# High halves of the probabilities made by ScalarE in all slots but the gate's two, low context sums copied from PSUM by VectorE

## The chip, the cores and the metric

The program runs on one core of one Trainium2 chip. The metric is the device time of one execution, in microseconds. Three runs of the kernel before took 1525.63, 1527.33 and 1527.07 us; the median is 1527.07.

## What is computed

Eight sequences of 512 tokens, 512 wide, each token first normalised. On the normalised tokens stand two blocks: a mixture of 32 experts with a shared expert, whose output goes through silu and becomes a gate, and a multi-head attention with 16 heads of 32. The result is x + attention * silu(experts). What the change touches is the attention:

```
q, k, v = split(xn @ Wqkv.T + b)            # 16 heads, 32 wide, 512 tokens
scores  = einsum('bthd,bshd->bhts', q, k) / sqrt(32)
attn    = softmax(scores)
ctx     = einsum('bhts,bshd->bthd', attn, v)
s       = ctx @ out_w.T + out_b
out     = x + s * silu(ffn(xn))
```

## The kernel before

The program has three stages, one behind the other: tokens (normalising, routing, shared expert), experts, attention. The change is in the attention stage, which fills the time from about 640 us to the end.

**Precision.** TensorE takes fp32r operands. To keep fp32 accuracy each operand is held as a high half (the value rounded, by a copy into an fp32r tile) and a low half (value minus high half). The probabilities are such an operand: `probs` (fp32, in SBUF) becomes `p_hi` by a copy and `p_lo` by GpSimd's subtraction (L1505).

**Work and order.** A unit is one head of one sequence: 8 x 16 = 128 units. Four heads make a group, four groups (j = 0 to 3) a sequence or batch entry b. A unit has two slots, pair 0 and pair 1, each for 256 of the 512 key tokens, so a group has eight slots, s = 0 to 7. Every engine has a function `step(b, j)` with the eight slots of a group written out, and `over_groups` (L1116) runs the steps, the middle batches in a hardware loop. Each engine executes its own list strictly in order, and semaphores join them.

In slot s TensorE does (L1618 to L1650): the score product `sc` (L1556); `pv`, the weighting of values for the slot two before (L1567), into bank h % 2; `mx`, the scores of the next group for their maxima (L1545); then a product into one of two banks `aux`: in slots 0, 1, 2 and 7 half an output or half a v product (L1580, L1171), in slots 3 to 6 halves of the next q and k products (L1161). In slots 1 and 5 it also turns maxima (L1534). In sequence b = 0 the output halves do not exist yet, and in the last one the q and k products are missing from j = 2 on, so slots are shorter there.

ScalarE in a slot (L1346 to L1377): first any v_hi, q_hi, k_hi or neg_hi that is due, then the exponential `probs <- sc` (L1288). In pair-0 slots follows `head_out` (L1296) for the unit two before: the logarithm of the denominators (`norm`, L1301), then the copy of the low context sums to `ctx_low` (L1304), both from PSUM tile `pv`. In slot 2 follows `invert`, the exponential of minus the logarithm for the whole group (L1308), in pair-1 slots the copy `p_hi` (L1294), and in slot 3 or 4 `ctx_hi` (L1312), which waits for VectorE's normalise. The slots that `opens` names, 5 and 7 of j = 0, leave their copy to VectorE, because there ScalarE has the gate: `open_gate` (L1328), a table load, a Silu over 128x2048 and a table load back.

VectorE in a slot (L1457 to L1487): first the half product that is due (v_lo, or the output's bias and gate, L1414 and L1418), q_lo or k_lo; in slot 3 `normalise` (L1403, norm times ctx_sum, both in SBUF); in slot 4 or 5 `ctx_lo` (L1407); then the copy `p_hi` of pair-0 slots and of the gate's two (L1391), which waits for the exponential; then the maxima over `mx` (L1428), for which TensorE's next `mx` waits; then `head_out` (L1393), the sum of the high part in PSUM and `ctx_low`.

GpSimd (L1512): `p_lo` in every slot, a result addition (L1510) in slots 1 and 3 of j = 1 and 2, and in slot 2 of j = 3 the issue of an accumulating load into `gate` (L1519).

Buffers that tie these together: `probs`, `p_hi` and `p_lo` have two buffers, one for each pair. The exponential of a slot waits for the p_lo two slots before, the p_hi copy for the pv product two slots before, and `pv` bank h % 2 is free again when the sum of the unit two before is done (`ctx_added`).

Of the kernel before, what the change touches and what calls it, by code (L numbers as in the profile page):

```python
# [965 lines left out]
def attention_stage(nc, keep, mem, ident, low, w_hi, w_lo, xT_hi, xT_lo, qk_bias, v_bias, o_bias, xT, x, acc_rows, out,  # L966
# [80 lines left out]
    def rows(h, part):  # L1047

        part = 2 - part if h % 2 else part
        return slice(part * HD, (part + 1) * HD)  # L1050
# [58 lines left out]
    def opens(s, j):  # L1109

        return j == 0 and s in (5, 7)
# [170 lines left out]
    def scalar(act):  # L1282
        nc.scalar.preload_act_table_set("natural_log_exp_and_others")
        def exponentials(unit, pair):
            act.wait_ge(sc_done, 2 * unit + pair + 1)
            if not isinstance(unit, int) or unit > 0:
                act.wait_ge(plo_done, 2 * unit + pair - 1)
            act.activation(probs[pair][:], sc[:], ACT.Exp, scale=SCALE).then_inc(exp_done, 1)  # L1288

        def high_probs(unit, pair):  # L1290
            act.wait_ge(exp_done, 2 * unit + pair + 1)
            if not isinstance(unit, int) or unit > 0:
                act.wait_ge(pv_done, 2 * unit + pair - 1)
            act.activation(p_hi[pair][:], probs[pair][:], ACT.Copy).then_inc(phi_done[pair], 1)  # L1294

        def head_out(unit, g, g2, h):  # L1296

            act.wait_ge(pv_done, 2 * unit + 2)
            if h == 0 and (not isinstance(g, int) or g > 1):
                act.wait_ge(clo_done, g - 1)  # L1300
            act.activation(norm[g2][h * HD:(h + 1) * HD, :], pv[h % 2][rows(h, 2), :], ACT.Ln  # L1301
                           ).then_inc(log_done, 1)
            act.wait_ge(ctx_added, unit)
            act.activation(ctx_low[:], pv[h % 2][rows(h, 1), :], ACT.Copy).then_inc(low_copied, 1)  # L1304

        def invert(g, g2):
            act.wait_ge(log_done, GH * (g + 1))
            act.activation(norm[g2][:], norm[g2][:], ACT.Exp, scale=-1.0).then_inc(inv_done, 1)  # L1308

        def ctx_high(g, c):  # L1310
            act.wait_ge(nrm_done, g + 1)
            act.activation(ctx_hi[:, c, :], norm[c % 2][:], ACT.Identity, bias=v_bias[:, c:c + 1]  # L1312
                           ).then_inc(chi_done, 1)

        def max_high(pair, bank, ready, g):
            act.wait_ge(aux_done, ready)
            act.wait_ge(neg_stacked[pair], 32 * g)
            act.activation(neg_hi[pair][:], aux[bank][0:2 * TT, 0:P], ACT.Copy).then_inc(max_high_done, 1)

        for s in range(1, TT):  # L1320
            v_high_part(act, s % 2, 3 + s, 0, s)
        max_high(0, 0, 7, 0)
        qk_high(act, 0, 1, 8, 1, 1)
        qk_high(act, 1, 0, 9, 1, 1)
        weights_read(act)
        v_high_part(act, 1, 10, 1, 0)

        def open_gate(b):  # L1328

            act.wait_ge(acc_added, 16 * (b + 1))  # L1330
            act.activation(gate[:], gate[:], ACT.Silu).then_inc(gate_done, 1)
            nc.scalar.preload_act_table_set("natural_log_exp_and_others")

        def step(b, j):
            g = G * b + j
            first = isinstance(b, int) and g == 0

            def values(b2, j2, n):
                if has(b2, j2, f"x{n}") and product(j2, n)[0] == "v":
                    _, _, half, s = product(j2, n)  # L1340
                    if half and not (isinstance(b2, int) and b2 == 0 and j2 == 0):

                        act.wait_ge(pv_done, 2 * (GH * g - 1) + s // 2 + 1)
                    v_high_part(act, BANK[f"x{n}"], made(b2, j2, f"x{n}"), half, s)

            for s in range(2 * GH):  # L1346
                h, pair = divmod(s, 2)
                unit = GH * g + h
                if s == 0 and j > 0:
                    values(*before(b, j), 3)  # L1350
                if 0 < s < 4:
                    values(b, j, s - 1)
                if s == 5 and has(b, j, "q"):
                    qk_high(act, 0, BANK["q"], made(b, j, "q"), g + 2, (j + 2) % G)
                if s == 7 and has(b, j, "k"):
                    qk_high(act, 1, BANK["k"], made(b, j, "k"), g + 2, (j + 2) % G)
                if s == 6 and has(b, j, "max0"):
                    max_high(0, BANK["max0"], made(b, j, "max0"), g + 1)
                exponentials(unit, pair)
                if s == 5 and j == 0 and has(b, 1, "x0"):  # L1360
                    open_gate(b - 1)
                if pair == 0 and (h >= 2 or not first):
                    head_out(unit - 2, g if h >= 2 else g - 1, (j if h >= 2 else j + 1) % 2, (h - 2) % GH)
                if s == 0 and j == 0 and not first:
                    values(*before(b, j), 3)
                if s == 2 and not first:
                    invert(g - 1, (j + 1) % 2)
                if pair == 1 and not opens(s, j):
                    high_probs(unit, 1)
                if s == 1:  # L1370
                    max_high(1, BANK["max1"], made(b, j, "max1"), g)
                if s == 3 and j == 2:
                    if has(b, j, "x2"):
                        act.wait_ge(aux_done, made(b, j, "x2"))
                    ctx_high(g - 2, 0)
                if s == (4 if j == 2 else 3) and j != 1 and not first:
                    ctx_high(g - 1, (j - 1) % G)  # L1377

        over_groups(act, step)
        head_out(UNITS - 2, G * B - 1, 1, 2)  # L1380
        head_out(UNITS - 1, G * B - 1, 1, 3)
        invert(G * B - 1, 1)
        ctx_high(G * B - 1, G - 1)
        open_gate(B - 1)

    def vector(dve):
        def high_probs(unit, pair):
            dve.wait_ge(exp_done, 2 * unit + pair + 1)
            if not isinstance(unit, int) or unit > 0:
                dve.wait_ge(pv_done, 2 * unit + pair - 1)  # L1390
            dve.tensor_copy(p_hi[pair][:], probs[pair][:]).then_inc(phi_done[pair], 1)  # L1391

        def head_out(unit, g, h):  # L1393
            dve.wait_ge(low_copied, unit + 1)
            if h == 0:
                dve.wait_ge(nrm_done, g)
            dve.tensor_tensor(ctx_sum[h * HD:(h + 1) * HD, :], pv[h % 2][rows(h, 0), :], ctx_low[:], ALU.add
                              ).then_inc(ctx_added, 1)
# [44 lines left out]
        def step(b, j):  # L1443
# [13 lines left out]
            for s in range(2 * GH):  # L1457
                h, pair = divmod(s, 2)
                unit = GH * g + h
                if s == 6 and has(b, j, "max0"):  # L1460
                    max_low(0, BANK["max0"], g + 1)
                if s == 0 and j > 0:
                    half_product(*before(b, j), 3)
                if 0 < s < 4:
                    half_product(b, j, s - 1)
                if s == 5 and has(b, j, "q"):
                    qk_low(dve, 0, BANK["q"], g + 2, (j + 2) % G)
                if s == 7 and has(b, j, "k"):
                    qk_low(dve, 1, BANK["k"], g + 2, (j + 2) % G)
                if s == 3 and not first:  # L1470
                    normalise(g - 1, (j + 1) % 2)
                if s == 4 and j == 2:
                    ctx_low_part(g - 2, 0)
                if s == (5 if j == 2 else 4) and j != 1 and not first:
                    ctx_low_part(g - 1, (j - 1) % G)
                if pair == 0 or opens(s, j):
                    high_probs(unit, pair)
                if s == 0:
                    maxima(g, GH - 1, 1)
                elif follows(b, j, 1):  # L1480
                    maxima(g + 1, (s - 1) // 2, (s + 1) % 2)
                if s == 0 and j == 0 and not first:
                    half_product(*before(b, j), 3)
                if pair == 0 and (h >= 2 or not first):
                    head_out(unit - 2, g if h >= 2 else g - 1, (h - 2) % GH)
                if s == 1:
                    max_low(1, BANK["max1"], g)  # L1487

        over_groups(dve, step)
        head_out(UNITS - 2, G * B - 1, 2)  # L1490
        head_out(UNITS - 1, G * B - 1, 3)
        normalise(G * B - 1, 1)
        ctx_low_part(G * B - 1, G - 1)
        for tt, at in enumerate(last_out):
# [341 lines left out]
```

## Time and profile before

| | |
|---|---|
| median of three runs | 1527.07 us |
| the profiled execution | 1525.51 us |
| its span, first to last instruction | 1523.8 us |
| mean granted TensorE clock | 0.987 |
| TensorE busy | 1442.3 us (95%) |
| VectorE busy | 1028.6 us (68%) |
| ScalarE busy | 936.2 us (61%) |
| GpSimd busy | 977.1 us (64%) |

The shares are over the whole span with its three stages. Times of instructions below come from the profiled execution. In rows, PE is TensorE, PEld its weight loads, DVE VectorE, ACT ScalarE, POOL GpSimd, SP SyncE, and SPq its DMA queue; L1288 is line 1288 of the kernel. `<-` joins output and input, or a waiting instruction and what released it.

### The profile page before, as it was taken

Reading aid. Unit: us, or ns where it says so; the run is one execution under the profiler, and the core shown is the slowest. Engines: PE = TensorE matmul, PEld = TensorE weight load, DVE = VectorE, ACT = ScalarE, POOL = GpSimd, SP = SyncE. Lnnn points to the kernel's source line nnn. Section 1 sums busy time; section 2 is a strip of 40 time slices with the busy share of each in tenths; the row PEclk is TensorE's granted clock in tenths of the full one; section 3 lists DMA queues with packets and bytes.
Section 4 is the critical chain, followed back from the end, with each engine's and each line's share of the span. In section 5 each row is a group of like instructions: output and inputs, shape, how many; then the busy total and the mean of one; then the engine's idle time right before and its main releaser. Section 6 shows DMA issues by size and latency. Waiting matters only on the chain.

```text
span 1523.8 us, 23337 instructions
## 1 busy us (share of the span) xinstructions
PE 1442.3 (95%) x7524; PEld 1158.6 (76%) x7524; DVE 1028.6 (68%) x1674; ACT 936.2 (61%) x1281; POOL 977.1 (64%) x590
## 2 busy tenths in 40 slices
PE   3999999998999999899999999999999999999986
PEld 2777777777888888766777777777778778778764
DVE  6776666532343222588788788888788887887784
ACT  3433333323555444377867877878778778778775
POOL 1444444444665764477688688687787687787775
PEclk9999999998999999999999999999999999999998
DMA  8244444627999996436446356346337347256243
GB/s 285 106 164 166 166 165 165 263 74 243 341 328 319 272 280 157 81 58 165 80 115 154 67 140 148 67 119 149 73 111 169 59 122 161 49 147 136 59 149 83
DMA packets 106365, 234.60 MB, mean 154 GB/s; under 512 B 19632, under 2 KB 20656, under 8 KB 101952
## 3 DMA queue, kind: packets, MB, share of 16 engines
q1 hardware_dynamic: 87344, 203.29, 45.2%
q0 software_dynamic: 18960, 30.52, 10.1%
q8 instruction: 35, 0.57, 0.2%
q14 instruction: 26, 0.21, 0.1%
HBM read 120.98 MB, written 61.97 MB: 120 GB/s over the span
## 4 chain that ended last, share of the span: by engine, by line
PE 78%; DVE 9%; issue 5%; ACT 3%; DMA 2%; POOL 1%; SPq 0%; DVEq 0%; POOLq 0%; ACTq 0%
PE pv L1567 11%; PE gu L617 11%; PE aux L1161 9%; PE gup L906 9%; PE mx L1545 6%; PE sc L1556 6%; PE yp L921 6%; PE aux L1171 6%; PE tp L647 5%; PE aux L1580 4%; DVE neg_max L1428 3%; PE tpe L894 2%; DVE p_hi L1391 2%; ACT probs L1288 2%; PE lgT L577 1%
## 5 line engine op out<-in xcount | busy, mean ns | idle before, releaser
L1505 POOL TENSOR_TENSOR p_lo<-probs,p_hi 128x1024 fp32r<-128x1024 f32 x256 | 619.6, 2421 | 215.0 <-DVE p_hi L1391 137.1
L1288 ACT ACTIVATE probs<-sc 128x1024 f32<-128x1024 f32 x256 | 262.1, 1024 | 112.9 <-PE sc L1556 107.9
L1428 DVE TENSOR_REDUCE neg_max<-mx 128x2 f32<-128x1024 f32 x256 | 311.3, 1216 | 11.1 <-PE mx L1545 9.2
L1567 PE MATMUL pv<-p_hi,v_cols 128*96 128x512 f32 x512 | 204.0, 398 | 4.4 <-POOL p_lo L1505 4.2
L1567 PE MATMUL pv<-p_lo,v_cols 128*96 128x512 f32 x512 | 202.6, 396 | 0.0
L1391 DVE CAST p_hi<-probs 128x1024 fp32r<-128x1024 f32 x144 | 131.3, 911 | 92.0 <-ACT probs L1288 85.1
L1545 PE MATMUL mx<-k_stack,q_stack 96*128 96x512 f32 x512 | 165.7, 405 | 16.4 <-DVE neg_max L1428 15.6
L1556 PE MATMUL sc<-q_stack,k_stack 98*128 98x512 f32 x512 | 166.4, 406 | 8.1 <-ACT probs L1288 6.2
L275 POOL DMA_INDIRECT slot_table<-entry,slot_no x128 | 127.8, 999 | 43.7 <-issue 43.7
L788 POOL DMA_INDIRECT acc_rows<-ys,tokens x64 | 94.8, 1482 | 89.4 <-ACT ys L852 65.1
L906 PEld LDWEIGHTS gup<-xt,raw_gu 128*128 128x128 f32 x1024 | 144.5, 198 | 5.6 <-issue 2.2
L906 PE MATMUL gup<-xt,raw_gu 128*128 128x160 f32 x1024 | 146.3, 301 | 1.8 <-ACT xt L817 1.8
L1545 PEld LDWEIGHTS mx<-k_stack,q_stack 96*128 96x128 f32 x512 | 93.3, 190 | 57.1 <-DVE neg_max L1428 29.1
L1294 ACT ACTIVATE p_hi<-probs 128x1024 fp32r<-128x1024 f32 x112 | 118.8, 1060 | 4.6 <-PE pv L1567 1.1
L1567 PEld LDWEIGHTS pv<-p_hi,v_cols 128*96 128x96 f32 x512 | 82.9, 162 | 39.2 <-POOL p_lo L1505 10.0
L1567 PEld LDWEIGHTS pv<-p_lo,v_cols 128*96 128x96 f32 x512 | 83.6, 163 | 35.7
L1556 PEld LDWEIGHTS sc<-q_stack,k_stack 98*128 98x128 f32 x512 | 85.9, 191 | 26.1 <-ACT probs L1288 9.4
L617 PE MATMUL gu<-xT_hi,sw_hi 128*128 128x512 f32 x256 | 103.6, 405 | 0.0
L617 PE MATMUL gu<-xT_lo,sw_hi 128*128 128x512 f32 x256 | 102.1, 399 | 0.0
L617 PE MATMUL gu<-xT_hi,sw_lo 128*128 128x512 f32 x256 | 102.1, 399 | 0.0
L1161 PE MATMUL aux<-xT_hi,w_hi 128*128 128x512 f32 x256 | 101.3, 396 | 0.4 <-DMA xT_lo<-xT 0.4
L1161 PE MATMUL aux<-xT_lo,w_hi 128*128 128x512 f32 x256 | 101.6, 397 | 0.0
(196 smaller groups left out, 3072.7 us busy)
## 6 DMA issues: line engine op xcount, KB each, us to landing
raw_gu<-in_W_gate_dram SPq DMA_DIRECT2D x32, 512.0 KB, 5.3
raw_gu<-in_W_up_dram SPq DMA_DIRECT2D x32, 512.0 KB, 8.2
raw_dn<-in_W_down_dram SPq DMA_DIRECT2D x32, 512.0 KB, 9.0
q_stack<-q_hi SPq DMA_DIRECT2D x128, 128.0 KB, 3.2
k_stack<-k_hi SPq DMA_DIRECT2D x128, 128.0 KB, 3.2
xT_hi<-xT SPq DMA_DIRECT2D x9, 1024.0 KB, 4.9
xT_lo<-xT SPq DMA_DIRECT2D x9, 1024.0 KB, 8.8
xin<-in_x_dram SPq DMA_DIRECT2D x8, 1024.0 KB, 8.3
```

What stands on the lines that cost most here:

```text
L275: pool.indirect_dma_start(out=table, out_offset=bass.IndirectOffsetOnAxis(ap=slot_no[:, j:j + 1], axis=0), in_=entry[:, t, k, :], in_offse ...
L617: last = pe.matmul(gu[mt % 2][:, j, :], w[:, k, at:at + P], xt[:, k, :], start=(k == 0 and q == 0), stop=(k == KT - 1 and q == 2))
L906: last = pe.matmul(gup[e % 2][:, it, j * CAP:(j + 1) * CAP], raw_gu[e % NW][:, j, k, at], xt[e % 2][:, k, :], start=(k == 0), stop=(k == K ...
L1161: last = pe.matmul(aux[bank][:], w[:, k, cols], xt[:, k, :], start=(k == 0 and q == 0), stop=(k == KT - 1 and q == 2))
L1288: act.activation(probs[pair][:], sc[:], ACT.Exp, scale=SCALE).then_inc(exp_done, 1)
L1294: act.activation(p_hi[pair][:], probs[pair][:], ACT.Copy).then_inc(phi_done[pair], 1)
L1391: dve.tensor_copy(p_hi[pair][:], probs[pair][:]).then_inc(phi_done[pair], 1)
L1428: dve.tensor_reduce(neg_max[h // 2][:, h % 2, 2 * tp:2 * tp + 2], mx[:], AX.X, ALU.max, negate=True).then_inc(mx_read, 1)
L1505: pool.tensor_tensor(p_lo[pair][:], probs[pair][:], p_hi[pair][:].bitcast(F32), ALU.subtract).then_inc(plo_done, 1)
L1545: last = pe.matmul(mx[:, n, :], stack[0][g2][0:K3, h, at], stack[1][g2][0:K3, h, :], start=True, stop=True)
L1556: last = pe.matmul(sc[:, n, :], stack[1][g2][:, h, at], stack[0][g2][:, h, :], start=True, stop=True)
L1567: last = pe.matmul(pv[h % 2][0:VW, :], v_cols[c // 2][:, 2 * pair + n, (c % 2) * 2 + h // 2, first:first + 3, :] .rearrange("p b d -> p (b ...
```

## The change

`head_out` of ScalarE keeps only the logarithm. The copy of the low context sums becomes an instruction of VectorE, `head_low`, placed in every pair-0 slot ahead of the maxima; VectorE's `head_out`, behind the maxima, now also waits for the logarithm, since its semaphore `ctx_added` frees the PSUM bank that both read. The high halves of the probabilities are made by ScalarE in pair-0 slots as well, behind the logarithm and, in slot 2, the inversion; VectorE makes those of slots 5 and 7 of j = 0 alone. Behind the last group the copies and sums of the last two units alternate.

```diff
--- before.py
+++ after.py
@@ -1300,8 +1300,6 @@
                 act.wait_ge(clo_done, g - 1)
             act.activation(norm[g2][h * HD:(h + 1) * HD, :], pv[h % 2][rows(h, 2), :], ACT.Ln
                            ).then_inc(log_done, 1)
-            act.wait_ge(ctx_added, unit)
-            act.activation(ctx_low[:], pv[h % 2][rows(h, 1), :], ACT.Copy).then_inc(low_copied, 1)
 
         def invert(g, g2):
             act.wait_ge(log_done, GH * (g + 1))
@@ -1365,8 +1363,8 @@
                     values(*before(b, j), 3)
                 if s == 2 and not first:
                     invert(g - 1, (j + 1) % 2)
-                if pair == 1 and not opens(s, j):
-                    high_probs(unit, 1)
+                if not opens(s, j):
+                    high_probs(unit, pair)
                 if s == 1:
                     max_high(1, BANK["max1"], made(b, j, "max1"), g)
                 if s == 3 and j == 2:
@@ -1390,7 +1388,13 @@
                 dve.wait_ge(pv_done, 2 * unit + pair - 1)
             dve.tensor_copy(p_hi[pair][:], probs[pair][:]).then_inc(phi_done[pair], 1)
 
+        def head_low(unit, h):
+            dve.wait_ge(pv_done, 2 * unit + 2)
+            dve.wait_ge(ctx_added, unit)
+            dve.tensor_copy(ctx_low[:], pv[h % 2][rows(h, 1), :]).then_inc(low_copied, 1)
+
         def head_out(unit, g, h):
+            dve.wait_ge(log_done, unit + 1)
             dve.wait_ge(low_copied, unit + 1)
             if h == 0:
                 dve.wait_ge(nrm_done, g)
@@ -1473,8 +1477,10 @@
                     ctx_low_part(g - 2, 0)
                 if s == (5 if j == 2 else 4) and j != 1 and not first:
                     ctx_low_part(g - 1, (j - 1) % G)
-                if pair == 0 or opens(s, j):
+                if opens(s, j):
                     high_probs(unit, pair)
+                if pair == 0 and (h >= 2 or not first):
+                    head_low(unit - 2, (h - 2) % GH)
                 if s == 0:
                     maxima(g, GH - 1, 1)
                 elif follows(b, j, 1):
@@ -1487,8 +1493,9 @@
                     max_low(1, BANK["max1"], g)
 
         over_groups(dve, step)
-        head_out(UNITS - 2, G * B - 1, 2)
-        head_out(UNITS - 1, G * B - 1, 3)
+        for h in (2, 3):
+            head_low(UNITS - GH + h, h)
+            head_out(UNITS - GH + h, G * B - 1, h)
         normalise(G * B - 1, 1)
         ctx_low_part(G * B - 1, G - 1)
         for tt, at in enumerate(last_out):
```

## Rows read from the trace of the kernel before

**Rows 1.** Windows, 1000 to 1100 us: busy us (instructions) by engine, clock, DMA
```profile
1000.00:1100.00 100.00, 97.67 (x502) 77.49 (x501) 81.55 (x102) 78.61 (x105) 76.46 (x34) 1.00 0.50 120
```

**Rows 2.** Source view, L1270: durations in ns, first and last start in us
```profile
L1270 SPq DMA_DIRECT2D xT_hi<-xT x8: 338/349/586, 685.3 to 1453.2; - x8
```

**Rows 3.** Waits, 700 to 1500 us: us in total, times, longest
```profile
PEld mx L1545 <- DVE neg_max L1428: 22.7, 34, 2.9
```

**Rows 4.** Groups, 640 to 1524 us: busy us, mean ns, idle before, releasers
```profile
L1391 DVE CAST p_hi<-probs 128x1024 fp32r<-128x1024 f32 x143 | 130.6, 913 | 91.5 <-ACT probs L1288 84.7 <-PE pv L1567 6.7
...
L1294 ACT ACTIVATE p_hi<-probs 128x1024 fp32r<-128x1024 f32 x112 | 118.8, 1060 | 4.6 <-PE pv L1567 1.1
...
L1397 DVE TENSOR_TENSOR ctx_sum<-pv,ctx_low 32x512 f32<-32x512 f32 x128 | 87.3, 682 | 8.9 <-ACT ctx_low L1304 5.9
```

**Rows 5.** Timeline, slots 2 to 5 of a group j=3: start us, us, engine, line
```profile
1047.92 1.03 ACT L1288 ACTIVATE probs<-sc 128x1024 f32<-128x1024 f32 x1 [0.16 <-PE sc L1556]
...
1048.97 0.59 ACT L1301 ACTIVATE norm<-pv 32x512 f32<-32x512 f32 x1
...
1049.07 0.70 DVE L1391 CAST p_hi<-probs 128x1024 fp32r<-128x1024 f32 x1 [0.85 <-ACT probs L1288]
...
1049.59 0.59 ACT L1304 ACTIVATE ctx_low<-pv 32x512 f32<-32x512 f32 x1
...
1049.85 2.41 POOL L1505 TENSOR_TENSOR p_lo<-probs,p_hi 128x1024 fp32r<-128x1024 f32 x1 [0.82 <-DVE p_hi L1391]
...
1050.08 0.62 ACT L1308 ACTIVATE norm<-norm 128x512 f32<-128x512 f32 x1
...
1051.99 0.81 DVE L1403 TENSOR_TENSOR norm<-norm,ctx_sum 128x512 f32<-128x512 f32 x1
...
1052.19 1.27 POOL L1519 DMA_DIRECT2D gate<-acc_rows  x1
...
1053.34 2.56 POOL L1505 TENSOR_TENSOR p_lo<-probs,p_hi 128x1024 fp32r<-128x1024 f32 x1
...
1053.89 2.56 DVE L1407 SCALAR_TENSOR_TENSOR ctx_lo<-norm,v_bias,ctx_hi 128x512 fp32r<-128x512 f32 x1
...
1055.10 0.63 PE L1545 MATMUL mx<-k_stack,q_stack 96*128 96x512 f32 x2
...
1058.36 0.62 PE L1545 MATMUL mx<-k_stack,q_stack 96*128 96x512 f32 x2
```

**Rows 6.** Timeline, a ScalarE copy and the p_lo behind it
```profile
1058.93 1.06 ACT L1294 ACTIVATE p_hi<-probs 128x1024 fp32r<-128x1024 f32 x1
...
1060.07 2.40 POOL L1505 TENSOR_TENSOR p_lo<-probs,p_hi 128x1024 fp32r<-128x1024 f32 x1 [0.52 <-ACT p_hi L1294]
```

**Rows 7.** Timeline, last batch, slots 2 to 4 of j=2
```profile
1459.70 1.03 ACT L1288 ACTIVATE probs<-sc 128x1024 f32<-128x1024 f32 x1 [1.27 <-PE sc L1556]
...
1465.17 2.39 POOL L1505 TENSOR_TENSOR p_lo<-probs,p_hi 128x1024 fp32r<-128x1024 f32 x1 [0.16 <-ACT p_hi L1294]
...
1465.23 2.88 DVE L1403 TENSOR_TENSOR norm<-norm,ctx_sum 128x512 f32<-128x512 f32 x1
...
1468.03 1.21 DVE L1428 TENSOR_REDUCE neg_max<-mx 128x2 f32<-128x1024 f32 x1
```

**Rows 8.** Timeline, slots 4 and 5 of a group j=2
```profile
1030.63 1.21 DVE L1428 TENSOR_REDUCE neg_max<-mx 128x2 f32<-128x1024 f32 x1
...
1031.90 0.73 PE L1545 MATMUL mx<-k_stack,q_stack 96*128 96x512 f32 x2 [0.99 <-DVE neg_max L1428]
```

**Rows 9.** Timeline, the gate's slots, 1084 to 1102 us
```profile
1084.52 1.02 ACT L1288 ACTIVATE probs<-sc 128x1024 f32<-128x1024 f32 x1
...
1090.26 1.00 ACT L1288 ACTIVATE probs<-sc 128x1024 f32<-128x1024 f32 x1
...
1094.62 0.68 DVE L1391 CAST p_hi<-probs 128x1024 fp32r<-128x1024 f32 x1
...
1101.10 0.27 PE L1534 MATMUL aux<-ident,neg_max 128*8 128x128 f32 x1 [0.52 <-DVE gate L1418]
```

## The prediction

> **What bounds the kernel now.** I read the windows first. In a stretch of steady attention TensorE is busy 97.67 us of 100, VectorE 81.55, ScalarE 78.61, GpSimd 76.46, at a full granted clock [rows 1]. So TensorE sets the pace, and moving load between the others matters only where TensorE waits for them. The load of xT is issued once per sequence, eight times from 685.3 to 1453.2 [rows 2]: a period of 32 slots takes 767.9/7 = 109.7 us. The waits say what TensorE lost between 700 and 1500: most of it, 22.7 us in 34 waits, is the mx product waiting for VectorE's maxima [rows 3]. That makes VectorE look like the engine to relieve, and the change relieves it.
>
> I call a slot T when its sc product starts. From the timeline an unhindered slot is 3.26 us (mx product to mx product, 1055.10 to 1058.36, [rows 5]), and its mx product starts 1.40 us after T.
>
> **What the change moves.** The groups give durations [rows 4]. Of 256 high-half copies, 144 are VectorE's (mean 913 ns) and 112 ScalarE's (1060 ns). After the change VectorE keeps the 16 of the gate's slots. ScalarE gains 128 x 1.06 = 136 us and loses 128 low-context copies of 0.59 [rows 5] = 76 us: net +60 us of work. VectorE loses 128 x 0.91 = 117 us and gains 128 copies of 32x512 from PSUM. No such copy is in the trace. Bounds: the sum of the same shape from the same PSUM tile takes 682 ns [rows 4]; the 1024-wide copy from SBUF takes 0.70 us [rows 5], so half of it would be 0.35. I take 0.65, near the row that reads the same PSUM tile, and keep 0.35 to 0.72 for the range; at 0.35 the stalls of j=3 and of the gate below are each 0.3 us shorter, 14 x 0.3 = 4 us in all. The Trainium skill's page "VectorE: DVE Perf Modes", section "Why PSUM operands drop a tier", says that an fp32 operand in PSUM holds VectorE to its basic rate, which speaks for the long end; by it the sum stands, by the 1024-wide row it would be those 4 us less. ScalarE's load per full group of eight slots becomes some 24 of 26 us: the exponential of the third slot, the logarithm, the inversion and the copy together still end before TensorE needs the next exponential, since that has 3.26 - 0.67 - 1.05 = 1.5 us of slack. No DMA moves; SP's queue only sees its sources (q_lo, k_lo, neg_lo) earlier or later. The waits added are short: VectorE's sum waits for the logarithm, which ends 1.65 us after the exponential's start, before the maxima ahead of the sum are over; ScalarE's copy waits for the pv product of two slots before, which ends about when its exponential does, and behind it the next exponential is queued. What is late next is GpSimd's p_lo.
>
> So the load is covered. The price lies in **when** the copy comes. On VectorE a pair-0 copy starts right behind the exponential. On ScalarE it stands behind the logarithm, and in slot 2 behind the inversion too.
>
> **The place that decides: slots 2 to 5 of each group**, worked on the group of [rows 5].
> - Slot 2 now: exponential at 1047.92, copy on VectorE at 1049.07, GpSimd's p_lo at 1049.85, over at 1052.26.
> - Slot 2 after: logarithm +1.05, inversion +0.61 (logarithm to its follower), copy +0.55 (follower to inversion is 0.49; between 0.49 and 0.64), then 1.14 from the copy's start to GpSimd's start [rows 6]: p_lo starts at 1051.27 and ends at 1053.67, 1.4 us later than now.
> - VectorE's normalise (two SBUF inputs) is ready at about 1051.9, behind v_lo. Now it starts as p_lo ends. How such an instruction fares against a running p_lo shows in two places: norm started at 1465.23 during a p_lo of 1465.17 to 1467.56 and took 2.88 us; ctx_lo started at 1053.89 during a p_lo ending at 1055.90 and took 2.56 [rows 5, 7]. Both end 0.55 us after the p_lo: they are stopped until GpSimd is done. After the change normalise meets a p_lo already running and ends at 1053.67 + 0.55 = 1054.22.
> - The maxima then start at 1054.14, and the mx product follows 1.27 us after their start (1030.63 to 1031.90, [rows 8]), at 1055.41 instead of 1055.10. With some 0.1 us for a TensorE that has to restart: 0.4 us lost. This happens in the full groups j=1 and j=3; in j=0 it is swallowed by the gate's wait, in j=2 it meets a stall that exists already.
> - In j=3 GpSimd also issues its accumulating load behind that p_lo, and its next p_lo ends 3.64 us after the first (1052.26 to 1055.90), so now at 1057.31. ctx_lo is caught by it and ends at 1057.86. Now the new copy comes, 0.65, and the maxima start at 1058.53, mx at 1059.80, while it was wanted at 1058.36 + 0.4 = 1058.76. Another 1.04 + 0.1 lost. Sum for j=3: 1.54 us.
>
> **The gate (j=0).** Slot 5's exponential started at 1084.52, then table load, Silu, table load, and slot 6's exponential at 1090.26 [rows 9]. After: ScalarE reaches slot 5 0.3 us later (its copies of slots 2 and 4, and ctx_hi waiting for the late normalise). Slot 6's exponential is then at 1090.54, and by the same steps (1.05, 0.55, 1.14) its p_lo starts at 1093.28 and ends at 1095.67. The copy of slot 7 stays on VectorE. It started at 1094.62 [rows 9]; now it is caught by that p_lo until 1096.22, and the maxima behind it come 0.9 us later. Against this stands that mx of slot 7 no longer waits for maxima behind a copy (0.45), and that TensorE waits at the turn anyway, at 1101.10 [rows 9]. Carried through slot by slot, that turn comes at 1101.65: 0.55 us lost per gate.
>
> **j=2.** Here TensorE waits now for maxima stuck behind ctx_lo and a copy stopped by GpSimd: mx at 1031.90 [rows 8], over 1.1 us late. Without the copy these maxima come 0.6 us earlier. But ScalarE then has logarithm, copy, ctx_hi, q_hi ahead of slot 5's exponential (1032.3), and the second ctx_lo is caught by a p_lo until 1034.1, so mx of slot 6 starts at 1035.3 as before. Gain given back: I take +0.1.
>
> **The two ends.** In the last batch the q and k products are missing, slots are short, and GpSimd's chain sets the pace: copy on VectorE stopped by the p_lo of the other pair, then p_lo. Taken off VectorE this shortens each pair of slots by some 0.15, and the maxima at 1468.03 [rows 7] come at 1459.70 + 6.2 = 1465.9. Most of that 2.1 is given back at the next p_lo. Behind the last head the inversion no longer waits for the low copy, 0.6. I take -2.4 for the last batch and -1.3 for the first, where short slots stand too. Ends between 0 and -6.
>
> **Sum.** j=3: 7 x 1.54 = +10.8. Gate: 7 x 0.55 = +3.9. j=1: 7 x 0.35 = +2.5. j=2: 6 x 0.1 = +0.6. Ends -3.7. Together +14 us. The profiled execution took 1525.5 us (span 1523.8), so 1539.6; it lies 1.6 below the median of the runs, 1527.1, which gives 1541.
>
> **Rivals.**
> - **Relief** (faster). The maxima no longer stand behind a copy that waits for an exponential, and the p_lo arrives late without catching anything that matters. All of the 22.7 us go: 1527.1 - 22.7 = 1504. With a part of the catches, about 1517. For it: [rows 3]. Against: it needs normalise to start before p_lo of slot 2, and v_lo ahead of it ends too late by 0.6 us. It decides if normalise is not stopped in slot 3. 0.24.
> - **Even.** The catches are half as dear (7 us), the ends give 4 to 6: 1527 +- 3. 0.10.
> - **ScalarE becomes the bound.** If the exponentials of slots 3 to 5 slip past their 1.5 us and the gate's wait grows by another 1.5 us a batch, 10 us come on top: 1551. Against it: ScalarE is idle 21 us of 100 [rows 1] and gains some 7. 0.12.
> - **The low copy is stopped as well.** If it ran like the SBUF copy it would be held by the p_lo of the slot before, about 1 us in every pair-0 slot; most slots have 1.4 us of slack at mx, so it costs about 0.3 in the slots that are already late: 1545. The sum that reads the same tile, 682 ns on the mean of 128 [rows 4], speaks against. 0.04. The Trainium skill's page "SBUF — State Buffer", section "Who interferes with whom", says that a VectorE instruction with at most one SBUF input and outside the two-port modes does not contend with GpSimd; no run here shows it for this copy.
> - My forecast: 0.50.
>
> **Numbers.** A measurement of this kernel tells a change from none at about 0.2%, 3 us. Slower is forecast, ScalarE-bound, stopped copy: 0.66. Same 0.10, faster 0.24. The range runs from inside the relief case, 1515, to the ScalarE-bound one, 1551.
>
> **What would show it.** Right: normalise takes about 2 us or more in most groups, ctx_lo of j=3 ends with a p_lo near 3.9 us after the slot's sc, the batch period is near 111.7, waits of mx for the maxima sit in slots 4 and 5 of j=3, the low copy takes 0.6 to 0.7. Wrong: a period under 109.7, normalise at 0.7 to 0.8 us, or exponentials that start late for ScalarE's own queue rather than for sc.

## The result, and the profile after

The changed kernel takes 1540.29 us (median of four executions, 1539.21 to 1541.63) against 1526.35 for the kernel before beside it: a ratio of 1.0094 [1.0079, 1.0108], slower by 14 us. The profiled execution took 1541.63 us, its span is 1539.3, 15.5 more than before, at a mean granted clock of 0.988 (0.987 before), so the clock does not explain the difference as a whole; in the last batch it moves, as told below. The kernel before, run again beside each batch of experiments, took 1525.45 to 1526.94 us.

Windows of the kernel after, 1000 to 1100 us (columns as in [rows 1]):

```profile
1000.00:1100.00 100.00, 97.65 (x491) 76.28 (x489) 84.10 (x100) 82.62 (x103) 76.38 (x34) 1.00 0.48 115
```

ScalarE rose by 4 us in 100. VectorE, which lost 128 long copies for 128 short ones, rose too, by 2.6. The groups of 640 to 1540 us say why:

```profile
L1294 ACT ACTIVATE p_hi<-probs 128x1024 fp32r<-128x1024 f32 x239 | 252.3, 1056 | 6.5 <-PE pv L1574 1.4
...
L1394 DVE COPY ctx_low<-pv 32x512 f32<-32x512 f32 x128 | 87.3, 682 | 8.9 <-PE pv L1574 4.9
...
L1407 DVE TENSOR_TENSOR norm<-norm,ctx_sum 128x512 f32<-128x512 f32 x32 | 70.4, 2200 | 0.4
```

The low copy takes 682 ns on the mean of 128, as the sum of [rows 4] does. Normalise takes 2200 ns; its row of before had 28.0 us in 32, a mean of 874. It does the same work and is 42 us "busier", since an instruction that is stopped counts as busy. The waits of 700 to 1520 us:

```profile
PEld mx L1552 <- DVE neg_max L1432: 44.1, 68, 1.5
...
PE mx L1552 <- DVE neg_max L1432: 13.2, 23, 1.4
```

The wait that the change seems to aim at has doubled, from 22.7 us in 34 [rows 3] to 44.1 in 68 for the weight load (PEld); the matmul's own wait (PE) went from 10.8 in 15 to 13.2 in 23. The issues of xT run from 685.5 to 1468.7, eight times (source view of L1270), so a sequence takes 783.2/7 = 111.9 us, for 109.7 before. The timeline of slots 2 to 5 of the group that answers to [rows 5]:

```profile
1054.93 1.03 ACT L1288 ACTIVATE probs<-sc 128x1024 f32<-128x1024 f32 x1 [0.16 <-PE sc L1563]
...
1055.98 0.59 ACT L1301 ACTIVATE norm<-pv 32x512 f32<-32x512 f32 x1
1056.60 0.63 ACT L1306 ACTIVATE norm<-norm 128x512 f32<-128x512 f32 x1
1057.14 1.04 ACT L1294 ACTIVATE p_hi<-probs 128x1024 fp32r<-128x1024 f32 x1
1058.26 2.40 POOL L1512 TENSOR_TENSOR p_lo<-probs,p_hi 128x1024 fp32r<-128x1024 f32 x1 [2.21 <-ACT p_hi L1294]
...
1058.82 2.39 DVE L1407 TENSOR_TENSOR norm<-norm,ctx_sum 128x512 f32<-128x512 f32 x1
...
1060.60 1.28 POOL L1526 DMA_DIRECT2D gate<-acc_rows  x1
...
1061.13 1.21 DVE L1432 TENSOR_REDUCE neg_max<-mx 128x2 f32<-128x1024 f32 x1
1061.42 2.89 POOL L1512 TENSOR_TENSOR p_lo<-probs,p_hi 128x1024 fp32r<-128x1024 f32 x1
1062.27 2.60 DVE L1411 SCALAR_TENSOR_TENSOR ctx_lo<-norm,v_bias,ctx_hi 128x512 fp32r<-128x512 f32 x1
1062.39 0.73 PE L1552 MATMUL mx<-k_stack,q_stack 96*128 96x512 f32 x2
...
1064.90 0.68 DVE L1394 COPY ctx_low<-pv 32x512 f32<-32x512 f32 x1
1065.61 1.22 DVE L1432 TENSOR_REDUCE neg_max<-mx 128x2 f32<-128x1024 f32 x1
...
1066.89 0.73 PE L1552 MATMUL mx<-k_stack,q_stack 96*128 96x512 f32 x2 [0.97 <-DVE neg_max L1432]
```

Read it from p_lo: it starts 3.33 us after the exponential (1.93 before), because logarithm and inversion stand ahead of the high half. Normalise arrives 0.56 later, is stopped, and ends at 1061.21, 0.55 behind p_lo's end of 1060.66. The load's issue pushes the next p_lo to 1061.42, ctx_lo is stopped in its turn, and low copy and maxima follow: mx to mx is 4.50 us where [rows 5] have 3.26.

**Slot by slot.** From the 256 starts of `sc` in the timeline of each kernel I took the length of every slot, sc to sc, and its mean over the six middle sequences (us; the last column is the group):

```
before      s0   s1   s2   s3   s4   s5   s6   s7
  j=0     3.29 3.65 3.29 3.27 3.25 3.29 4.40 3.93   28.36
  j=1     3.30 4.08 3.29 3.27 3.25 3.29 3.34 3.30   27.12
  j=2     3.30 3.62 3.28 3.31 3.38 4.54 3.33 3.29   28.04
  j=3     3.29 3.41 3.29 3.24 3.25 3.27 3.32 3.29   26.35
after
  j=0     3.29 3.41 3.29 3.27 3.60 3.69 4.00 3.39   27.92
  j=1     4.46 3.90 3.29 3.27 3.60 3.30 3.35 3.30   28.47
  j=2     3.30 3.41 3.28 3.27 3.63 3.66 3.80 3.29   27.63
  j=3     3.29 3.41 3.28 3.25 3.63 4.51 3.32 3.29   27.99
```

A sequence grew from 109.87 to 112.01 us. An unhindered slot is 3.25 to 3.4; everything above is a wait of TensorE. Slot 4 lost 0.35 to 0.38 in j = 0, 1 and 3; slot 5 of j = 3 lost 1.24; the gate's delay moved from slots 6 and 7 of j = 0 into slot 0 of j = 1. Against that, slot 1 **gained** 0.18 to 0.24 in three groups, and j = 2 spread its one stall over three slots.

The gate in the timeline of after; the rows answer to [rows 9]:

```profile
1093.27 1.02 ACT L1288 ACTIVATE probs<-sc 128x1024 f32<-128x1024 f32 x1
...
1099.00 1.00 ACT L1288 ACTIVATE probs<-sc 128x1024 f32<-128x1024 f32 x1
...
1101.77 2.41 POOL L1512 TENSOR_TENSOR p_lo<-probs,p_hi 128x1024 fp32r<-128x1024 f32 x1 [3.47 <-ACT p_hi L1294]
...
1103.22 1.51 DVE L1389 CAST p_hi<-probs 128x1024 fp32r<-128x1024 f32 x1 [0.17 <-ACT probs L1288]
...
1110.27 0.27 PE L1541 MATMUL aux<-ident,neg_max 128*8 128x128 f32 x1 [0.31 <-DVE gate L1422]
```

VectorE's copy of slot 7 arrives 1.45 us into a p_lo and ends at 1104.73, 0.55 behind it. From the exponential of slot 5 to the turn it is now 17.00 us, for 1101.10 - 1084.52 = 16.58.

### The profile page after: what moved, and what is told of

It reads as the page before. It is cut to its first block and busy times, and to the rows that moved or that the text cites. A ratio compares the mean times of both kernels' runs of the same rounds, so it can differ in the third digit from the quotient of the medians.

```text
span 1539.3 us, 23603 instructions
## 1 busy us (share of the span) xinstructions
PE 1451.5 (94%) x7524; PEld 1155.3 (75%) x7524; DVE 1062.5 (69%) x1674; ACT 982.5 (64%) x1281; POOL 980.5 (64%) x590
## 5 line engine op out<-in xcount | busy, mean ns | idle before, releaser
L1512 POOL TENSOR_TENSOR p_lo<-probs,p_hi 128x1024 fp32r<-128x1024 f32 x256 | 628.4, 2463 | 227.3 <-ACT p_hi L1294 214.3
L1294 ACT ACTIVATE p_hi<-probs 128x1024 fp32r<-128x1024 f32 x240 | 253.4, 1056 | 6.5 <-PE pv L1574 1.4
L1552 PE MATMUL mx<-k_stack,q_stack 96*128 96x512 f32 x512 | 168.8, 411 | 21.7 <-DVE neg_max L1432 16.9
L1161 PE MATMUL aux<-xT_hi,w_lo 128*128 128x512 f32 x256 | 101.1, 395 | 0.0
```

What stands on the lines that cost most here:

```text
L1161: last = pe.matmul(aux[bank][:], w[:, k, cols], xt[:, k, :], start=(k == 0 and q == 0), stop=(k == KT - 1 and q == 2))
L1512: pool.tensor_tensor(p_lo[pair][:], probs[pair][:], p_hi[pair][:].bitcast(F32), ALU.subtract).then_inc(plo_done, 1)
L1552: last = pe.matmul(mx[:, n, :], stack[0][g2][0:K3, h, at], stack[1][g2][0:K3, h, :], start=True, stop=True)
```

## The experiments

**Theory:** the high half of slot 2 comes too late, p_lo then stops normalise, and in j = 3 everything behind it. **Rivals:** the added load of ScalarE does it, or the low copy on VectorE, or the load's issue on GpSimd by itself. Edits are against the changed kernel unless said otherwise. Ratios are to the kernel before.

**1. The same work, the high half first.** ScalarE makes the high half ahead of logarithm and inversion.

```diff
+                if not opens(s, j):
+                    high_probs(unit, pair)
                 if pair == 0 and (h >= 2 or not first):
...
                     invert(g - 1, (j + 1) % 2)
-                if not opens(s, j):
-                    high_probs(unit, pair)
```

> The changed kernel, but ScalarE makes the high half right behind the exponential, ahead of the logarithm and the inversion; the work of every engine stays the same. Lateness theory: p_lo of slot 2 starts 2.2 us after that slot's exponential instead of 3.35, normalise ends 1.15 us earlier and TensorE's waits for the maxima in slots 4 and 5 mostly go: 1527 us, between 1520 and 1531, period of a sequence near 110. Load rival (ScalarE simply has too much to do): the same load, so 1538 to 1542. Copy rival (the low copy on VectorE is what costs): 1538 to 1542.

Measured: 1517.03 us, 0.9936 [0.9919, 0.9953]. 23 us less than the changed kernel with the same instructions, so order and not load is what costs. It came 3 us under the expected range. Its timeline:

```profile
1046.41 1.03 ACT L1288 ACTIVATE probs<-sc 128x1024 f32<-128x1024 f32 x1 [0.16 <-PE sc L1563]
...
1047.47 1.06 ACT L1294 ACTIVATE p_hi<-probs 128x1024 fp32r<-128x1024 f32 x1
...
1048.61 2.40 POOL L1512 TENSOR_TENSOR p_lo<-probs,p_hi 128x1024 fp32r<-128x1024 f32 x1 [1.08 <-ACT p_hi L1294]
...
1050.46 1.10 DVE L1407 TENSOR_TENSOR norm<-norm,ctx_sum 128x512 f32<-128x512 f32 x1
...
1055.14 2.38 POOL L1512 TENSOR_TENSOR p_lo<-probs,p_hi 128x1024 fp32r<-128x1024 f32 x1 [0.48 <-ACT p_hi L1294]
1055.25 0.68 DVE L1394 COPY ctx_low<-pv 32x512 f32<-32x512 f32 x1
```

p_lo starts 2.20 us after the exponential instead of 3.33, and normalise meets only its last half microsecond (1.10 instead of 2.39). The last two rows also show a low copy that starts 0.11 into a p_lo and still takes 0.68: the copy is not stopped. In the changed kernel at least 71 of the 128 low copies start while a p_lo runs, and all 128 take 681 to 683 ns. In the Trainium skill, page "SBUF — State Buffer", section "Who interferes with whom", a VectorE instruction with at most one SBUF input, outside the modes that use two ports, does not contend with GpSimd; the low copy, which reads PSUM, agrees with that by these numbers.

**2. The same, in slot 2 alone** (`if s == 2` for the early place, `and s != 2` at the late one).

> The changed kernel, but in slot 2 alone ScalarE makes the high half ahead of the logarithm and the inversion; slots 0, 4 and 6 stay. If slot 2 decides: normalise near 1.1 us, slot 4's 0.35 us goes in four groups and slot 5 of j=3 falls from 4.5 to about 3.8 us, 2.1 us in each of 7 sequences: 1523 to 1528, the rest to the 1517 of the copy first everywhere lies at the gate and in the short slots. If slot 2 is no more than the other slots: about 1534.

Measured: 1520.69 us, 0.9956 [0.9942, 0.9970]. It came 2 us under the expected range. Slot 2 alone carries 20 of the 23 us. Slot 4 is back at 3.25 in j = 0, 1 and 3, slot 5 of j = 3 falls from 4.51 to 3.80.

**3. VectorE makes the high half of slot 2** (`opens` also holds for s == 2).

> The changed kernel, but in slot 2 of every group VectorE makes the high half again, as before the change: 31 of the 128 moved copies go back. Lateness theory: slot 2 is the place that decides, so normalise is back at about 0.8 us and groups j=1 and j=3 lose their stalls: 1524 to 1530. Load rival: a quarter of the load goes back, so a quarter of the 14 us: 1536 to 1538. Copy rival: 1538 to 1542.

Measured: 1549.92 us, 1.0155 [1.0138, 1.0172]. A miss of 20 us and more. In j = 3 the theory held (26.57 a group), but j = 1 went to 30.54, with 3.85 and 5.11 in slots 3 and 4, and j = 2 to 28.84. Slots 2 to 4 of j = 1 in its timeline:

```profile
1117.69 1.28 DVE L1389 CAST p_hi<-probs 128x1024 fp32r<-128x1024 f32 x1 [0.79 <-ACT probs L1288]
...
1119.01 0.68 DVE L1394 COPY ctx_low<-pv 32x512 f32<-32x512 f32 x1
...
1121.00 0.73 PE L1552 MATMUL mx<-k_stack,q_stack 96*128 96x512 f32 x2 [0.34 <-DVE neg_max L1432]
...
1121.96 2.40 POOL L1512 TENSOR_TENSOR p_lo<-probs,p_hi 128x1024 fp32r<-128x1024 f32 x1 [0.52 <-ACT p_hi L1294]
1122.51 2.40 DVE L1407 TENSOR_TENSOR norm<-norm,ctx_sum 128x512 f32<-128x512 f32 x1
...
1126.10 0.73 PE L1552 MATMUL mx<-k_stack,q_stack 96*128 96x512 f32 x2 [1.58 <-DVE neg_max L1432]
```

Copy (1.28 us, itself stopped by a p_lo; about 0.7 when nothing stops it) and low copy together stand ahead of the maxima, mx is late, and normalise now comes so late that the **next** p_lo, of slot 3, stops it. Normalise has a window between two p_lo, and it can be missed on either side.

**4. Only the high halves move** (against the kernel before); the low copy stays on ScalarE, between logarithm and inversion.

> Only the high halves are moved to ScalarE; the low copy stays there too, between logarithm and inversion. Lateness theory: p_lo of slot 2 comes another 0.6 us later than in the changed kernel, normalise ends that much later, about 0.6 us more is lost in each of four groups: 1550 to 1560. Copy rival: VectorE is free of the low copy, so faster than the changed kernel, near 1526. Load rival: ScalarE has 76 us more than in the changed kernel, slower than it as well, 1555 and more, with exponentials that start late in all slots.

Measured: 1558.58 us, 1.0216 [1.0198, 1.0234]. Both the lateness theory and the load rival had named this time, so the time alone decides nothing between them. The slots do: the load rival wanted late exponentials in all slots, but slots 0 to 3 keep their 3.24 to 3.45 us in every group, except slot 0 of j = 1 behind the gate. What grew is slot 4, 3.96 to 4.12 in all four groups, with slots 5 to 7 behind it in some; normalise's mean is 2222 ns. The later the high half, the dearer.

**5. Only the low copy moves** (against the kernel before; `head_low` ahead of the maxima, behind VectorE's high half).

> Only the low copy is moved to VectorE; the high halves stay where they were before the change. The copy takes 0.68 us ahead of the maxima of each pair-0 slot, where VectorE also has the high half. Lateness theory: normalise and p_lo stay as before, the copy adds to the stalls that exist (j=2 slot 4, gate) and makes one in j=3 slot 4: about 2 us per sequence, 1535 to 1543. If the low copy cost nothing by itself: 1526.

Measured: 1584.77 us, 1.0388 [1.0366, 1.0411]. A miss of 40 us. The expectation counted 0.68 us in slots that were late already. But slot 1 grew in every group (4.44, 4.92, 4.43, 4.11), slot 4 of j = 2 to 5.95 and slot 7 of j = 0 to 4.77. Its waits between 700 and 1520 us:

```profile
POOL p_lo L1512 <- DVE p_hi L1389: 144.3, 119, 7.0
...
PEld mx L1552 <- DVE neg_max L1432: 64.7, 109, 2.5
```

The two halves of the change cost 32 and 58 us alone and 14 together: they are not additive, since each alone leaves one engine with both copies ahead of what the next one waits for. Of the 58 a part may be TensorE's granted clock, which was 0.980 to 0.982 in these runs and 0.987 to 0.989 in those of the kernel before; that part was not separated.

**6. The low copy behind the maxima.**

```diff
-                if pair == 0 and (h >= 2 or not first):
-                    head_low(unit - 2, (h - 2) % GH)
...
                 if pair == 0 and (h >= 2 or not first):
+                    head_low(unit - 2, (h - 2) % GH)
                     head_out(unit - 2, g if h >= 2 else g - 1, (h - 2) % GH)
```

> The changed kernel with VectorE's low copy behind the maxima instead of ahead of them; nothing else. The place of the copy: where VectorE is late (slots 4 of j=2 and j=3, slots 7 and 0 around the gate) the maxima come 0.7 us sooner, so j=3 keeps the half microsecond behind slot 3 and loses about 0.7 of its 1.6: two or three places of 0.5 to 0.7 in each of 7 sequences, 1528 to 1533. If only the late high half mattered: 1538 to 1542.

Measured: 1548.38 us, 1.0148 [1.0131, 1.0165]. Slot 5 of j = 3 fell from 4.51 to 3.92 as expected; slot 1 rose from 3.41 to 3.94 (j = 0), 3.97 (j = 2) and 3.62 (j = 3). Slots 0 and 1 of a j = 2 group in its timeline:

```profile
1023.33 1.23 DVE L1432 TENSOR_REDUCE neg_max<-mx 128x2 f32<-128x1024 f32 x1 [0.99 <-PE mx L1551]
...
1024.58 0.68 DVE L1394 COPY ctx_low<-pv 32x512 f32<-32x512 f32 x1
...
1025.37 0.68 DVE L1401 TENSOR_TENSOR ctx_sum<-pv,ctx_low 32x512 f32<-32x512 f32 x1
...
1026.42 0.42 DVE L1422 TENSOR_TENSOR gate<-aux,gate 128x256 f32<-128x256 f32 x1
...
1026.98 0.27 PE L1540 MATMUL aux<-ident,neg_max 128*8 128x128 f32 x1 [0.39 <-DVE gate L1422]
```

Two thirds of a microsecond that used to pass while VectorE waited for mx now stand between the maxima and the half product, for which the turn of slot 1 waits: it comes 2.44 us behind its sc (1024.54). The same group of the kernel before, read the same way, explains the gain in slot 1 that I had not foreseen. There the high half stands ahead of the maxima:

```profile
1014.34 0.73 DVE L1391 CAST p_hi<-probs 128x1024 fp32r<-128x1024 f32 x1 [0.80 <-ACT probs L1288]
...
1014.99 1.21 DVE L1428 TENSOR_REDUCE neg_max<-mx 128x2 f32<-128x1024 f32 x1
...
1017.29 0.42 DVE L1418 TENSOR_TENSOR gate<-aux,gate 128x256 f32<-128x256 f32 x1
...
1017.84 0.27 PE L1534 MATMUL aux<-ident,neg_max 128*8 128x128 f32 x1
```

Its sc starts at 1015.75, so the turn is 2.09 us behind it. In the changed kernel, where the low copy waits for no exponential, it is 1.88 (1025.04 - 1023.16): 0.21, the gain of slot 1.

**7. Edits 1 and 6 together.**

> Both: ScalarE makes the high half right behind the exponential, and VectorE's low copy stands behind the maxima. If the two are separate terms, the gain of the second comes off the first's 1517: 1509 to 1514. If they are one and the same stall, 1517.

Measured: 1526.11 us, 0.9999 [0.9989, 1.0009]. A miss of 12 us, for the reason of experiment 6: slot 5 of j = 3 is at 3.29 and normalise at 742 ns, but slot 1 of j = 0 is 4.66, of j = 2 3.97. In j = 0 the copy placed first adds to it: in experiment 1 alone, where v_hi is due behind it, that slot was already 3.87 for 3.41.

**8. The accumulating load issued in slot 5** (`if s == 5 and j == 3` for `s == 2`), to price the rival that its issue does it.

> The changed kernel, but GpSimd issues the accumulating load in slot 5 of j=3 instead of slot 2. Prediction's term for j=3: the issue delays p_lo of slot 3 by 1.2 us and so ctx_lo, the low copy and the maxima; without it j=3 is as long as j=0 is ahead of the gate, 1.0 to 1.2 us less in each of 7 sequences: 1531 to 1534. If the issue does not matter: 1538 to 1542.

Measured: 1545.68 us, 1.0123 [1.0105, 1.0141]. Slot 5 of j = 3 fell by 0.84 to 3.67, so the issue is one link of that stall. But the time rose, since slot 1 of the next j = 0 went from 3.41 to 4.89. Its waits:

```profile
PE mx L1552 <- DMA k_stack<-k_lo: 7.9, 6, 1.7
...
PEld sc L1563 <- DMA q_stack<-neg_lo: 4.1, 3, 2.3
```

The timeline of SyncE's queue around slot 1 of a j = 0 group, whose sc starts at 970.84 and whose load GpSimd had issued at 962.73 (from issue to landing this load takes 10.2 us at the median):

```profile
968.06 1.21 SPq L1208 DMA_DIRECT2D q_stack<-q_hi  x1
969.31 1.49 SPq L1208 DMA_DIRECT2D q_stack<-q_lo  x1
...
972.77 0.60 SPq L1208 DMA_DIRECT2D k_stack<-k_lo  x1
```

In the changed kernel the same two issues take 0.54 and 0.60 us, and the last k_lo follows its sc by 0.32 us (967.01 - 966.69), here by 1.93. So SyncE's queue was held while the load was under way; whether by the load's packets or otherwise was not separated.

**9. More load on ScalarE alone** (against the kernel before: an extra 128x384 copy of `o_bias` into spare memory in each pair-0 slot, at the place of the high half; nothing is left out).

> The kernel before, with an extra copy of 128x384 on ScalarE (about 0.5 us, into memory that nobody reads) in every pair-0 slot from the fourth group on, at the place where the changed kernel has its high half: ScalarE's load as in the changed kernel, and no high half is late. Lateness theory: the exponentials have slack, only the gate's starts 0.3 us later: 1528 to 1531. Load rival: 1538 and more.

Measured: 1527.95 us, 1.0010 [1.0000, 1.0020]. The extra copies take 58.9 us in all, as much as the net +60 of the change, and ScalarE is busy 83.63 us of 100 between 1000 and 1100 (82.62 in the changed kernel). Load as such costs next to nothing; this rival falls.

**10. A narrower low copy** (64 of 512 columns after the first group, so the context sums lack their fresh low part there).

> The changed kernel with the low copy on VectorE cut to 64 of its 512 columns after the first units, so the context sums lack the fresh low part in the other columns: the price of its size. It takes about 0.2 instead of 0.68 us. Prediction's term: slot 5 of j=3 0.5 us shorter, and as much at each place around the gate where VectorE is late (slots 0 and 1 of j=1): 1.0 to 1.5 us in each of 7 sequences, 1530 to 1534. If the copy's length is covered: 1540.

Measured: 1532.92 us, 1.0045 [1.0029, 1.0062]. The copy takes 216 ns instead of 682, 0.47 less. Slot 5 of j = 3 gives back exactly that, 4.51 to 4.04, slot 1 of j = 1 0.48; slot 4 stays at 3.60. So in those two slots its length is on the path one for one, and the 0.35 of slot 4 is not its doing.

**11. What the parts point to:** the high half first in every pair-0 slot but slot 0 of j = 0, and the low copy behind the maxima in slot 4 alone, where no half product follows.

```diff
+                if not opens(s, j) and (s, j) != (0, 0):
+                    high_probs(unit, pair)
...
-                if pair == 0 and (h >= 2 or not first):
+                if pair == 0 and s != 4 and (h >= 2 or not first):
                     head_low(unit - 2, (h - 2) % GH)
...
                 if pair == 0 and (h >= 2 or not first):
+                    if s == 4:
+                        head_low(unit - 2, (h - 2) % GH)
                     head_out(unit - 2, g if h >= 2 else g - 1, (h - 2) % GH)
```

> The copy ahead of the logarithm in all pair-0 slots but slot 0 of j=0, where v_hi is due and the turn in slot 1 waits for it; VectorE's low copy behind the maxima in slot 4 only. Against the version with the copy first everywhere (1517): slot 1 of j=0 falls by 0.5 us, slot 5 of j=3 by 0.45, together 7 us: 1508 to 1513. If phases shift so that other instructions are caught instead: 1517 to 1520.

Measured: 1509.34 us (1508.23 to 1509.72), 0.9884 [0.9868, 0.9901]: 18 us faster than the kernel before, 31 faster than the changed one. Groups are 27.58, 27.50, 26.39 and 26.38; in j = 2 and 3 no slot exceeds 3.42. Its waits of 700 to 1520 us:

```profile
PEld mx L1556 <- DVE neg_max L1434: 9.9, 28, 0.8
...
PE mx L1556 <- DVE neg_max L1434: 2.4, 8, 0.6
```

What is left lies at the gate: 4.39 in slot 6 of j = 0, 3.86 and 3.89 in slots 0 and 1 of j = 1.

## Why the prediction held, and where it did not

The forecast was 1541, measured 1540.3. In j = 3, the largest term, and at the gate the mechanism is the predicted one; in j = 2 and at the two ends it was not, and the sum owes its closeness in part to luck: these two errors, -3.0 and +3.6 us, cancel. By terms, from the group lengths of the two profiled executions over all sequences:

| term | predicted | measured |
|---|---|---|
| j = 3 | +10.8 | +11.5 |
| gate and j = 1 (groups j = 0 and 1) | +6.4 | +6.3 |
| j = 2 | +0.6 | -2.4 |
| the two ends | -3.7 | -0.1 |
| sum, on the profiled execution | +14 | +15.3 |

The medians differ by 13.9 us and the profiled executions by 16.1, since the one of after lay 1.3 above its median and the one of before 0.8 below; so the table's sum lies 1.4 us above the difference of the medians.

- **j = 3.** Slot 4 lost 0.38 (predicted 0.4), slot 5 1.24 (1.14). p_lo starts 3.33 us after the exponential (3.35), normalise ends 0.55 behind it, ctx_lo is stopped by the next: every step is in the rows. Experiments 1 and 2 undo all of slot 4's part and 0.71 of slot 5's (4.51 to 3.80); 10 confirms the low copy's share, and in 11, with that copy moved as well, slot 5 is at 3.29.
- **The gate.** Slot 7's copy is caught by p_lo and slot 4 of j = 1 loses 0.35, both as said. But slots 4 to 7 of j = 0 with 0 and 1 of j = 1 grew by 0.79 (22.25 to 23.04), not 0.55, and slot 1 of j = 0 gave 0.24, which stood in no term. The agreement of the line is one of two errors.
- **j = 2, the step that failed.** "Gain given back: I take +0.1" was -0.4 a group. About half of that miss lies in slots 4 to 6, where not all of the gain was given back (11.25 to 11.09, so -0.16 for +0.1), and most of the rest in slot 1, -0.21, which stood in no term. I followed VectorE's queue only from slot 2 on and never asked what the copy in slot 0 held up.
- **The ends.** The maxima of [rows 7] came at the exponential + 6.17 us, as said (6.2):

```profile
1475.42 1.03 ACT L1288 ACTIVATE probs<-sc 128x1024 f32<-128x1024 f32 x1 [1.14 <-PE sc L1563]
...
1481.59 1.21 DVE L1432 TENSOR_REDUCE neg_max<-mx 128x2 f32<-128x1024 f32 x1
```

  Slot 5 then starts 8.66 us after the sc of slot 2, before 11.28. Of those 2.6 us 1.7 are left at slot 6, 0.8 at slot 7 and at slot 6 of j = 3, and none at the last slot of the program. So "most of it is given back" was too mild: -0.4 for -2.4. The first groups changed by +0.3 for -1.3. No run was made on this, but the trace of after shows where the last 0.8 go:

```profile
1505.56 6.40 DVE L1411 SCALAR_TENSOR_TENSOR ctx_lo<-norm,v_bias,ctx_hi 128x512 fp32r<-128x512 f32 x1 [2.75 <-ACT ctx_hi L1310]
...
1513.59 0.45 PE L1574 MATMUL pv<-p_hi,v_cols 128*96 128x512 f32 x1 [1.47 <-DVE ctx_sum L1401]
```

  ctx_lo starts ahead of a p_lo (1506.15) and ends only behind the next one (over at 1511.40), at 1511.96; low copy and sum follow, and pv waits 1.47 us for the sum, so slot 6 takes 4.47 us for 3.64. TensorE's granted clock moved as well. Before, TensorE was idle 2.4 us of slot 4's 5.10 in j = 2, and the clock was 0.81 in that slot, 0.50 (its lower level, 1.2 GHz) in slot 5 and 0.72 in slot 6. After, it was idle 1.9 of slot 5's 4.39, and the clock was 0.66 and 0.78 in slots 6 and 7.
- **The low copy** was taken at 0.65 and is 0.682. The Trainium skill's page "VectorE: DVE Perf Modes", section "Why PSUM operands drop a tier", says that an fp32 operand in PSUM holds VectorE to its basic rate, and the trace agrees: from 64 to 512 columns (experiment 10) the copy grows by 466 ns, 1.04 ns a column, while the 1024 columns of the copy from SBUF take 0.70 us with everything [rows 5], under 0.7 ns a column.
- **The rivals.** Relief needed a normalise that no p_lo stops. Experiment 1 comes near it from the other side: normalise does not get ahead, but p_lo is over earlier, and only its last half microsecond is met. It gave 1517, the figure named for a partial relief, by another order than that rival had in mind. ScalarE as the bound falls with experiments 1 and 9. The low copy stopped by GpSimd falls with its 681 to 683 ns.

My own expectations in experiments 3, 5, 6, 7 and 8 missed by 12 to 42 us, all to the slow side, and those of 1 and 2 by 2 to 3 us to the fast side; 4, 9, 10 and 11 came in or at their ranges. The large misses are of one kind: I subtracted the stall that the edit removed and did not follow the moved instruction through the queue that it joined, or the transfer to where it landed.

## What to carry to other kernels

An operation moved to an engine with room is priced by its place first: here 59 us of added ScalarE work cost about 1.5 us, between 0 and 3 (experiment 9), and another order of the same instructions 23 us (experiment 1). Its length counts where it stands on the path, and there one for one (experiment 10). So list what stands ahead of it in the new queue, and see which instruction of a third engine will start later and what that will then overlap. Where VectorE instructions with two SBUF inputs, or long copies from SBUF to SBUF, alternate with GpSimd's work, check on which side of each GpSimd operation they fall, since in experiment 3 a normalise that came 0.55 us into the p_lo of slot 3 was stopped for nearly the whole of it. Total an edit's gain and loss over all slots that share the queue, not over the late ones alone.

## What the runs showed of the hardware that was not expected

- A stopped VectorE instruction ended 0.55 us behind the GpSimd operation, however long it had waited: normalise (1061.21 after 1060.66), the 128x1024 copy (1104.73 after 1104.18), ctx_lo (1064.87 after 1064.31, 0.56). When nothing stops them these three take 0.67 to 0.75 us, nearly the same, so no run here separates a fixed tail from the rest of their own work.
- In one place two GpSimd operations passed a stopped instruction: ctx_lo at 1505.56 ended behind the second p_lo, not the first, and took 6.40 us.
- Moving one GpSimd-issued load of 1 MB by three slots, with not a byte changed, cost 1.48 us in a slot some 8 us later (slot 1 of j = 0, 3.41 to 4.89), more than the 0.84 that it gave where it had stood.
